# Heads normalised without the division, value products that alternate between column halves, a different buffer for one join, and a new statement order on four engines

**Trace summary.** One profiled execution on the slowest core, in us unless ns is written; L12 is line 12 of the kernel. 1 busy time (PEld: TensorE's weight loads), 2 busy tenths in 40 slices (PEclk: granted clock), 3 DMA queues, 4 the chain that ended last, 5 costly groups with the idle time before them and its releaser, 6 DMA issues. The chain is left out here.

```text
span 110.8 us, 2569 instructions; the slowest of 8 cores (110.2 to 110.8 us)
## 1 busy us (share of the span) xinstructions
PE 101.7 (92%) x817; PEld 91.5 (83%) x817; DVE 76.1 (69%) x308; ACT 61.3 (55%) x165; POOL 41.9 (38%) x90
## 2 busy tenths in 40 slices
PE   6999998577999799999999999999999999999960
PEld 6999568453476697999999798999999999999950
DVE  5847977999529658594976596398685657525752
ACT  4028353658827998547376436446735846626330
POOL 8540003120730258787035859203758602140000
PEclk9999999999599999999999999999999999999997
DMA  2999999300000000000000000000100000100011
GB/s 64 208 257 245 296 299 327 136 0 3 0 0 6 0 0 0 0 0 6 3 0 0 9 0 0 0 0 6 47 3 0 3 6 0 47 0 6 0 47 47
DMA packets 2477, 5.73 MB, mean 52 GB/s; under 512 B 352, under 2 KB 1440, under 8 KB 2208
## 3 DMA queue, kind: packets, MB, share of 16 engines
q1 hardware_dynamic: 2464, 5.57, 17.6%
HBM read 5.05 MB, written 0.52 MB: 50 GB/s over the span
## 5 line engine op out<-in xcount | busy, mean ns | idle before, releaser
L743 ACT ACTIVATE hT<-pb,prm 128x256 f32<-128x256 f32 x64 | 27.9, 471 | 18.2 <-PE pb L1754 13.8
L1768 PE MATMUL pb<-w2s,hT 128*128 128x128 f32 x252 | 33.4, 276 | 0.0
L1768 PEld LDWEIGHTS pb<-w2s,hT 128*128 128x128 f32 x252 | 30.7, 191 | 0.1
L1263 DVE SCALAR_TENSOR_TENSOR acc<-pb,wr,acc 128x128 f32<-128x128 f32 x55 | 16.7, 344 | 9.1 <-PE pb L1768 8.9
L1752 PE MATMUL pb<-xnh,w1l 128*128 128x256 f32 x64 | 21.8, 341 | 0.7 <-ACT hT L743 0.7
L1754 PE MATMUL pb<-xnh,w1h 128*128 128x256 f32 x64 | 17.9, 280 | 0.0
L1753 PE MATMUL pb<-xnl,w1h 128*128 128x256 f32 x64 | 17.9, 280 | 0.0
L1752 PEld LDWEIGHTS pb<-xnh,w1l 128*128 128x128 f32 x64 | 12.1, 190 | 2.5 <-issue 1.4
L1753 PEld LDWEIGHTS pb<-xnl,w1h 128*128 128x128 f32 x64 | 12.2, 190 | 0.0
L1754 PEld LDWEIGHTS pb<-xnh,w1h 128*128 128x128 f32 x64 | 12.0, 188 | 0.0
L497 POOL TENSOR_TENSOR w1l<-w1f,w1h 128x256 fp32r<-128x256 f32 x8 | 5.8, 730 | 12.1 <-ACT w1h L699 12.1
(11 more groups left out here) (220 smaller groups left out, 203.6 us busy)
## 6 DMA issues: line engine op xcount, KB each, us to landing
w1f<-in_w SPq DMA_DIRECT2D x1, 1024.0 KB, 10.9
w2s<-in_w SPq DMA_DIRECT2D x1, 1024.0 KB, 13.9
vbd<-in_ctx_v SPq DMA_DIRECT2D x1, 792.0 KB, 13.0
xs<-in_x SPq DMA_DIRECT2D x1, 384.0 KB, 4.1
gmat<-in_gens SPq DMA_DIRECT2D x1, 384.0 KB, 4.3
cT<-in_ctx_t SPq DMA_DIRECT2D x1, 384.0 KB, 7.7
out<-res SPq DMA_DIRECT2D x3, 128.0 KB, 1.7
prm<-in_params SPq DMA_DIRECT2D x1, 287.0 KB, 11.2
```

Source lines behind the costliest of these rows:

```text
L743: a.activation(hT[:, e % 2, f, :], pb[:, f, 0:T], ACT.Gelu, bias=b1[:, HF * e + f:HF * e + f + 1]).then_inc(s_h, 1)
L1263: ins = v.scalar_tensor_tensor(out=acc[:, par, c, :], in0=product, scalar=weight, in1=acc[:, par, c, :], op0=ALU.mult, op1=ALU.add)
L1768: ins = m.matmul(output_bank(t, e, c), hT[:, e % 2, f, P * c:P * c + P], w2s[:, HF * e + f, :], start=(f == 0), stop=(f == HF - 1))
```

**Old kernel.**

| | before |
|---|---|
| time, median of 3 runs | 112.68 us (112.51 to 113.16) |
| span of the profiled execution, slowest core | 110.8 us (all cores 110.2 to 110.8); its own time is not listed apart from the runs |
| TensorE matmul (PE) busy | 101.7 us, 92% of the span, 817 instructions |
| VectorE (DVE) busy | 76.1 us, 69% |
| ScalarE (ACT) busy | 61.3 us, 55% |
| GpSimd (POOL) busy | 41.9 us, 38% |
| TensorE, 20 to 25 us | 2.87 of 5 us busy, 23 instructions |
| TensorE, 25 to 30 us | 4.45 of 5 us busy, 15 instructions, granted clock 0.73 |
| TensorE, 50 to 100 us | 49.9 of 50 us busy, 452 instructions |

**Task.**

```
log_D = cumsum differences of log_sigmoid(fg) + ig
D = exp(log_D - max_log_D)
C = (qh @ kh.T) / sqrt(DH) * D
normalizer = max(abs(C.sum(-1)), exp(-max_log_D))
h = (C / (normalizer + 1e-6)) @ vh
hn = (h - mean(h)) * rsqrt(var(h) + 1e-6) * outnorm_weight
x = x + hn
...
h = gelu(xn @ ew1[e] + eb1[e]);  eo = h @ ew2[e] + eb2[e]
moe_out = sum over e of eo * w_dense[e]        # two experts a token
for i in range(3): moe_out = moe_out @ expm(gens[i])
gate = sigmoid(concat(abel_out, moe_out) @ gc_w + gc_b)
x = x + residual + abel_out * (1 - gate) + moe_out * gate
```

**Change tried.** The reciprocal of the normalizer and the multiplication of the heads by it are gone. The heads are centred and squared as they come out of PSUM, and the square of the normalizer times 1e-6 is added to the variance instead of 1e-6. The `values` products run with the chunk g in the inner loop, so neighbours write different halves of the PSUM partitions. The first `exp_join` writes `poly[:, 1]` instead of `tm[:, 1]`. Semaphores that two engines raised are split in two. The statement lists of all four engines are in another order, written out tile by tile.

```diff
-            def inverse_sums(u):
-                link.need(("den", u, 2))
-                link.mark(("den", u, 3), v.reciprocal(den[:, :], den[:, :]))
-
-            def heads(u):
-                link.need(("den", u, 3))
-                v.tensor_tensor(hm[:, :, :].rearrange("p (b h) d -> p h b d", b=2),
...
+            def least_variance(u):
+
+                link.need(("den", u, 2))
+                link.mark(("den", u, 3), v.scalar_tensor_tensor(out=den[:, :], in0=den[:, :], scalar=EPS_HEAD,
+                                                                in1=den[:, :], op0=ALU.mult, op1=ALU.mult))
 
             def head_sums(u):
-                dve.wait_ge(s_hm, u + 1)
-                link.mark(("hsum", u), v.reduce_sum(hsum[:, :], hm[:, :, :], AX_X))
+                dve.wait_ge(s_pv, u + 1)
+                link.mark(("hsum", u), v.reduce_sum(hsum[:, :], head_products()[:, :, 0:DH], AX_X))
...
             def exp_join(i):
...
-                v.scalar_tensor_tensor(out=tm[:, i], in0=product, scalar=scale, in1=poly[:, i],
+                v.scalar_tensor_tensor(out=poly[:, 1] if i == 1 else tm[:, 0], in0=product, scalar=scale, in1=poly[:, i],
...
             def values(t):
...
-                for g in range(C):
-                    for h in range(NH):
+                for h in range(NH):
+                    for g in range(C):
                         ins = m.matmul(pa[S * g:S * g + S, 3, 2 * V1 * h:2 * V1 * h + 2 * V1],
...
 # ScalarE, from the norm of tile 0 to its first gelu
             norm_t(0)
-            gate_rows_of(2)
-            weights_high(1)
-            query_heads(2, 0)
+            weights_high(3)
+            weights_high(4)
+            weights_high(5)
+            gate_rows_of(3)
             exp_transposed(1)
-            weights_high(2)
             decay(1)
-            gate_rows_of(3)
             decay(2)
             decay(3)
             gelu(0, 0, 0)
-            query_heads(2, 1)
             gelu(0, 0, 1)
-            weights_high(3)
-            weights_high(4)
...
 # TensorE, the entry into the experts
             scores(1)
+            causal(3)
+            exponents(3)
+            each(exp_join, 1)
+            values(1)
             hidden(0, 0, 0)
-            causal(3)
-            each(exp_join, 1)
-            exponents(3)
-            values(1)
             hidden(0, 0, 1)
             each(exp_join, 0)
...
 # TensorE, tiles 2 and 3: a loop with one output after each pair of hidden, now written out
+            hidden(2, 3, 0)
+            hidden(2, 3, 1)
+            weights_t(2)
+            sums_t(1)
+            hidden(2, 4, 0)
+            hidden(2, 4, 1)
+            output(2, 2)
+            output(2, 3)
+            hidden(2, 5, 0)
+            hidden(2, 5, 1)
+            rotate(1)
+            hidden(2, 6, 0)
+            hidden(2, 6, 1)
+            norm_t(3)
+            output(2, 4)
+            output(2, 5)
...
```

More of the change, by code:

```diff
@@ L476, in base_sum @@
                 link.need(("shift", u))
+                after(pool, s_bab2, u - 1)
                 for c in range(C):
@@ L561, in _ @@
             head_rstd(1)
-            weights_low(4)
             normed_heads(1)
             residual(1)
-            weights_low(5)
             weights_low(6)
+            weights_low(7)
             norm_rstd(1)
-            weights_low(7)
             base_scale(1)
-            abel_sum(0)
             base_sum(1)
+            gate_abel(0)
             norm_low(1)
-            head_rstd(2)
-            normed_heads(2)
             expert_shares(1)
             expert_weights(1)
-            gate_abel(0)
+            head_rstd(2)
+            abel_sum(0)
+            normed_heads(2)
             residual(2)
             norm_rstd(2)
-            gate_abel(1)
             base_scale(2)
             base_sum(2)
-            abel_sum(1)
             norm_low(2)
-            head_rstd(3)
+            gate_abel(1)
             expert_shares(2)
             expert_weights(2)
[L588 to L604, removed]
+            head_rstd(3)
+            normed_heads(3)
+            residual(3)
+            abel_sum(1)
+            norm_rstd(3)
+            base_scale(3)
+            base_sum(3)
+            norm_low(3)
+            gate_abel(2)
+            expert_shares(3)
+            expert_weights(3)
+            abel_sum(2)
+            abel_sum(3)
+            gate_abel(3)
         @block.scalar
@@ L862, in _ @@
             gelu(1, 3, 1)
+            gelu_abel(1)
+            sums_t(0)
             gelu(1, 4, 0)
-            sums_t(0)
             gelu(1, 4, 1)
+            gelu(1, 5, 0)
+            weights_t(1)
+            gelu(1, 5, 1)
             norm_t(2)
-            weights_t(1)
-            gelu(1, 5, 0)
-            gelu(1, 5, 1)
             gelu(1, 6, 0)
-            mix_gate(0)
             gelu(1, 6, 1)
@@ L874, in _ @@
             gelu(1, 7, 1)
-            head_squares(3)
             gelu(2, 0, 0)
             gelu(2, 0, 1)
[L878 to L900, removed]
+            mix_gate(0)
+            head_squares(3)
+            route(2)
+            gelu(2, 1, 0)
+            gelu(2, 1, 1)
+            gelu(2, 2, 0)
+            gelu(2, 2, 1)
+            gelu(2, 3, 0)
+            gelu(2, 3, 1)
+            sums_t(1)
+            gelu(2, 4, 0)
+            gelu(2, 4, 1)
+            gelu(2, 5, 0)
+            gelu(2, 5, 1)
+            gelu_abel(2)
+            norm_t(3)
+            gelu(2, 6, 0)
+            gelu(2, 6, 1)
+            gelu(2, 7, 0)
+            gelu(2, 7, 1)
+            gelu(3, 0, 0)
+            gelu(3, 0, 1)
+            gelu(3, 1, 0)
+            gelu(3, 1, 1)
+            gelu(3, 2, 0)
+            gelu_abel(3)
+            mix_gate(1)
+            route(3)
+            gelu(3, 2, 1)
+            weights_t(2)
+            sums_t(2)
+            gelu(3, 3, 0)
+            gelu(3, 3, 1)
+            gelu(3, 4, 0)
+            gelu(3, 4, 1)
+            gelu(3, 5, 0)
+            gelu(3, 5, 1)
+            mix_gate(2)
+            gelu(3, 6, 0)
+            weights_t(3)
+            gelu(3, 6, 1)
+            gelu(3, 7, 0)
+            gelu(3, 7, 1)
+            last_sums_t(0)
+            last_sums_t(1)
+            last_mix_gate(0)
+            last_mix_gate(1)
         @block.vector
@@ L1270, in mix_abel @@
                 dve.wait_ge(s_z1, t + 1)
+                after(dve, s_zs, t)
                 v.reduce_sum(zab[:, :], z1[:, :, :], AX_X).then_inc(s_zab, 1)
@@ L1277, in mix_logit @@
                 after(dve, s_zt, t)
+                after(dve, s_res, t)
                 v.tensor_tensor(zs[:, :], turned[:, :, D], zab[:, :], ALU.add).then_inc(s_zs, 1)
@@ L1427, in _ @@
             safe_sums(2)
+            norm_apply(1)
+            head_sums(2)
+            centred_heads(2)
+            exp_square(2)
+            expert(0, 4)
+            expert(0, 5)
+            exp_square(3)
             logits_out(1)
-            inverse_sums(2)
             first_peak(1)
@@ L1432, in _ @@
             first_rank(1)
-            heads(2)
             first_hot(1)
-            head_sums(2)
-            centred_heads(2)
             other_logits(1)
-            exp_square(3)
-            expert(0, 5)
+            least_variance(2)
+            second_peak(1)
+            expert(0, 6)
+            second_keys(1)
+            expert(0, 7)
+            lead(1)
+            second_rank(1)
+            second_hot(1)
             square_sums(2)
-            expert(0, 6)
+            exp_square(4)
             head_variance(2)
-            second_peak(1)
-            expert(0, 7)
-            exp_square(4)
+            expert(1, 0)
+            rotation_first()
             head_scale(2)
-            second_keys(1)
-            second_rank(1)
-            lead(1)
-            rotation_first()
-            second_hot(1)
-            expert(1, 0)
-            rotation_product()
+            expert(1, 1)
+            rotation_product()
+            half_gate_bias()
+            rotation_gate()
+            expert(1, 2)
+            mix_abel(0)
+            rotated_biases()
             norm_stats(2)
@@ new lines, in _ @@
+            expert(2, 0)
+            expert(2, 1)
+            head_scale(3)
+            norm_stats(3)
+            norm_moments(3)
+            norm_variance(3)
+            expert(2, 2)
+            expert(2, 3)
+            norm_apply(3)
+            mix_weight(0)
+            mixed(0)
+            expert(2, 4)
+            expert(2, 5)
+            logits_out(3)
+            first_peak(3)
+            first_keys(3)
+            first_rank(3)
+            mix_logit(1)
+            mix_abel(2)
@@ new lines, in _ @@
+            expert(2, 6)
+            first_hot(3)
+            other_logits(3)
+            second_peak(3)
+            lead(3)
+            second_keys(3)
+            second_rank(3)
+            second_hot(3)
+            expert(2, 7)
+            expert(3, 0)
+            expert(3, 1)
+            mix_weight(1)
```

(100 more changed lines are left out.)

449 lines of the change are left out of this document (198 added, 251 removed).

**After the run.** The kernel now needs 3.0% less time.

| | before | after |
|---|---|---|
| time, median | 112.68 us (112.51 to 113.16, 3 runs) | 109.59 us (109.03 to 110.17, 4 runs) |
| ratio, 95% interval | | 0.9704 (0.9663 to 0.9745) |
| span of the profiled execution, slowest core | 110.8 us | 107.5 us |
| first output product, same core (5) | 37.88 us | 35.31 us |

A forecast was written before the change was run, and what follows sets the result against it. TensorE's gapless stream was taken to set the end. Gains of 1.0, 0.3, 0.6 and 0.6 us made 2.5 us, less 0.5 us for new waits: 112.68 - 2.0 = 110.7 us, range 108.8 to 112.6 us.

The forecast's parts named there:

- TensorE sets the end: TensorE from about 40 us on: no gaps, so a microsecond counts if cut from that stream or if it starts earlier.
- The exponents of tile 3 ahead of the join and the hidden step: Chain to the first gelu: exponents first, three weight roundings moved into ScalarE's idle time, stream starts 1.0 us earlier.
- Undivided heads: Heads lose a 0.20 us reciprocal and 0.42 us multiplication per tile; only tile 0's precede the stream, 0.3 us.
- Seven hidden entries fewer: In the stream: 36 hidden steps right after other products against 43, 7 x 0.09 = 0.6 us gained.
- Alternating value products: Value products, 0.97 us a tile: alternating halves may hide weight loads, 0.2 us for three tiles, 0.6 us (nothing to 1.5).
- 0.5 us off for new waits: In the stream: 0.5 us deducted from the gain for new waits, as its producers were tuned to another order.
- The rival: Paired outputs hold gelu buffers, five waits of 0.3 us; VectorE, nearly full, shrinks early gains: 113.6 us; slower had chance 0.11.

**Why the prediction had the side right and the gain too small.**

The kernel went from 112.7 to 109.6 us, by 3.3 us after the ratio of the runs (0.9704, 0.9663 to 0.9745); 110.7 us was forecast, a gain of 2.0. **The main cause is that the stream of expert products starts sooner**: the first output product came 3.4 us earlier on the median core and 2.6 us earlier on the slowest one; the stream itself gained 0.6. The 3.4 us have three parts, which add up to it within rounding (medians of the cores). From the first scores to the norm of tile 0 it is 0.4 us (13.9 to 13.5). From there to the scores of tile 1 it is 1.5 us (4.9 to 3.3), most of it the granted clock, which was back at full on seven of eight cores. From these scores to the first output it is 1.4 us (7.27 to 5.83), and there the order in each engine's list of statements does it: with TensorE's new entry order alone in the old kernel it was 6.35, with the undivided heads and the new value loop too 6.14. In whole runs, the entry alone gained 1.3 us (ratio 0.9882), the three edits together 1.6 (0.9856), the whole change 3.3; with only the entry put back into the new kernel, 2.6 of the 3.3 were gone (0.9932).

- *TensorE sets the end, so what starts its stream earlier counts in full.* Right. Behind the first output product TensorE waits 0.2 us in all, and what the entry won was kept to the end: with the entry alone, 1.0 us at the first output and 0.9 at the last result of the median core.
- *The exponents of tile 3 ahead of the join and the hidden step, as the stream waits for the last decay, a table load and the first gelu: 1.0 us.* In the old lists mechanism and size were right: TensorE waited 0.7 us for gelus there, 0.1 us with that edit alone, and the first output moved by 1.0 us. **In the new kernel the term was mis-sized**: with the old entry put back, the stretch from the scores of tile 1 to the first output took 7.3 us on four cores and 7.8 on the other four, against 5.8. So the entry is worth 1.5 to 2.0 us there, as the old one would wait for what VectorE's new list makes late; the rest of the 2.6 us of that run lies ahead of this stretch, where its profiled execution shows four cores at half clock. The chain no longer sets the start, either: on the slowest core the table load ended at 33.21 us, the first gelu waited 0.57 us more for its hidden products, and TensorE waited for no gelu.
- *Undivided heads: 0.3 us, from tile 0 alone.* That edit alone gave a ratio of 0.9973 (0.9923 to 1.0023) and 0.2 us between first scores and first output: in agreement, not resolved. Putting the division back into the new kernel cost 2.2 us, part of it perhaps by where it was put; the stream then waited 0.92 us at one place for VectorE.
- *Seven hidden entries fewer, 0.09 us each: 0.6 us.* Over the whole kernel it is seven; from the first to the last output product the trace has 34 such entries against 40, so six count in the stream. An entry lasts 0.205 us to the next start against 0.118 for an inner one: 6 x 0.087 = 0.5 us.
- *Alternating value products: 0.2 us a tile, 0.6 in all.* 0.28 us a tile: 16 products take 0.69 instead of 0.97 us, and with the old loop put back it was 0.97 again. The Trainium skill says of the tiles into which the array can be split, in "TensorEngine Tiling (Array Packing)", section Key Properties: "Different tiles can execute LdWeights and Matmul in parallel"; the traces agree: neighbours in different halves start some 0.006 us apart, in pairs, and the sixteen take 0.62 us from start to next start against 0.90.
- *0.5 us off for new waits.* **This step failed at the lists.** In the stream almost nothing waits (0.2 us), but some 0.6 us goes back there all the same, 0.4 of it in the transposes of the matrix exponentials, which take longer to the next start; so the stream gained 0.5 to 0.6 us net, 67.1 to 66.5. But this was the only term that the new order of the other statements got, and it had the wrong sign: from the kernel with entry, heads and value loop to the whole change another 1.7 us is gained. Between the least disturbed core of each (one at full clock to its last products, the other at half clock only from 20.7 to 24.1 us) it is some 0.9 us, counted from their first scores to their end (95.3 and 94.5 us): 0.2 up to the scores of tile 1, 0.3 from there to the first output, 0.3 in the stream and behind it. The rest of the 1.7 is put down to the clock. One place is plain in the traces: VectorE had two polynomial terms ahead of tile 0's exponent operand (0.99 us for both) and a third ahead of the first decayed scores; now one stands ahead and two follow, and the first value products come 3.8 us after the first scores, not 5.1. But little of these 1.3 us is left at the norm of tile 0: 0.4 against the kernel before (13.5 and 13.9 us), some 0.2 against the kernel with the three edits (13.46 on its core at full clock, 13.25 and 13.30 on the best two of the new kernel). The new lists without the three edits were not run, so their share is a difference of two kernels.
- *The rival: two outputs now follow two pairs of hidden steps and hold the gelu buffers, five waits of 0.3 us, while VectorE takes up the early gains.* It did not come: no wait on a gelu is left in the stream, and the early gains were the larger part.

One statement of the new order was moved back by itself: four dummy products that warm TensorE up, ahead of the first transposes again. The new kernel lost some 1.7 us by it (0.9861), though the reverse move alone had given the old kernel nothing that could be told from none (0.9968, 0.9929 to 1.0006). Three of its eight cores in the profiled execution were at the lower clock a second time, at 10 to 13.6 us, and ended 1.6 us or more behind the rest; single cores of four other kernels had such a stretch too, so the place of these products is not its only cause.

The median core gained 4.2 us and the time 3.3, since the slowest core sets the time. The granted clock has a large part in which core that is. Core 0 of the kernel after, by stretches (us, busy time of PE, PEld, DVE, ACT and POOL, granted clock, DMA share, GB/s):

```profile
22.00:24.00 2.00, 1.99 (x10) 1.70 (x8) 1.87 (x9) 0.47 (x3) 1.34 (x3) 0.50 0.00 0
24.00:26.00 2.00, 1.61 (x9) 0.89 (x10) 1.50 (x5) 1.97 (x8) 0.00 (x0) 0.97 0.00 0
26.00:28.00 2.00, 2.00 (x8) 0.79 (x6) 0.66 (x4) 2.00 (x7) 1.17 (x2) 1.00 0.01 4
```

and core 5, the slowest:

```profile
22.00:24.00 2.00, 0.91 (x8) 0.61 (x6) 1.90 (x8) 1.46 (x5) 0.75 (x2) 0.50 0.01 4
24.00:26.00 2.00, 2.00 (x9) 1.35 (x8) 0.94 (x2) 1.39 (x5) 0.00 (x0) 0.50 0.00 0
26.00:28.00 2.00, 2.00 (x6) 1.19 (x5) 0.00 (x0) 2.00 (x8) 1.32 (x2) 0.50 0.02 4
```

Core 5 is at half clock while the exponents of tiles 1 and 2 run, core 0 is not: from the norm of tile 0 to the last exponents it needs 5.71 us, core 0 4.40. In the kernel before, all eight cores are at half clock until 29.4 to 30.7 us, over these products; after, seven of eight are back at full clock by 27 us. From the norm to the scores of tile 1 those seven need 3.1 to 3.5 us, core 5 4.5, all cores before 4.7 to 5.0. The old lists can be as quick there: with the undivided heads alone in the old kernel, one core was back at full clock at 25.8 us and needed 3.4 us, while a core at half clock needed 5.0. So a good 1 us of the median core's 3.4 is the clock. Whether the new order brings the low stretch forward or one execution differs from the next is open: with the old entry put back, and all other lists new, four cores needed 4.3 us there.

Core 5 was at half clock over exponents in both kernels, so it gives the gain with little of this: 2.5 us from its first scores to its end (0.4 to the norm, 0.3 to the scores of tile 1, 1.0 to the first output, 0.5 in the stream, 0.2 behind it). Its first scores also came 0.8 us sooner, which the median core does not show. By that the forecast of 2.0 us missed less than the time says, and part of the 3.3 us may be luck in where the low stretch fell.

**What to carry to other kernels.**

Where a stream that sets the end starts behind a chain through several engines, read what every engine's list holds ahead of each link of that chain, and follow a gain from link to link: here 1.3 us at the first value products was 0.4 us at the next norm. Price an order of statements as a whole: TensorE's new entry was worth 0.9 us on its stretch in the old lists, 1.5 to 2.0 us in the new ones. Compare medians over cores beside the time of the slowest, as the two moved by 4.2 and 3.3 us, and compare cores at the same clock before a difference is put down to an order.

**What was not expected of the hardware.**

- Sixteen products of 64 weight columns took 0.69 us with neighbours in different column halves, 0.97 us in the same half: 0.039 against 0.056 us from one start to the next.
- The same program met the lower clock at different places on its eight cores, and with four dummy products moved ahead of the first transposes, three of eight cores ran part of 10 to 15 us at the lower level (0.66 granted over those 5 us) and ended at 109.2 or 109.3 us, the undisturbed ones at 106.7. These are the levels of 1.2 and 2.4 GHz of which the Trainium skill tells in "TensorE: Matmul & The Clock Gate", Part 1: The HAM clock gate; the trace agrees with a granted clock of 0.50 in the slow stretches and 1.00 elsewhere.
- A core that escaped the lower clock until its last products were done (core 0 of the old kernel with the new entry, undivided heads and the new value loop) had its first output product at 34.61 us, the others between 35.5 and 38.1 us.
- The same products took 3.4 us on a core at full clock and 5.0 us on one at half clock, in one execution of one program (the old kernel with undivided heads, from the norm of tile 0 to the scores of tile 1).
